# Deformable-convolution kernel: row products one block ahead, column shifts from DMA to VectorE

## What was changed

1. The row products run one block ahead: those of block 0 are done in the opening of the stage, group n does those of block n+1, and the last group does none. The shifts and offsets of block n are done within group n, so nothing of them is left behind the last group.
2. The column shifts of the 256-channel offsets are done by VectorE as they already were for 64 channels: `side_shifts` reads the rows from PSUM and makes one multiplication and six multiply-adds into `T3`. ScalarE's row copy, the 7 transfers and `TP3` fall away.
3. ScalarE's normalization of block n+2 moves to taps 0 and 1 of a group; the copy of it into the tile for the table's transposes is an operation of its own (`side_tile`), at taps 5 and 6, with its own semaphore.
4. In the first group of a 256-channel stage ScalarE's copies of table tiles out of PSUM (`side_copy3`) run at taps 1 and 2 instead of 2 and 3.

```diff
@@ -152,9 +152,7 @@
         BASE3 = off.f32(NT, O3)
-        WP = W + 6
-        T3 = off.f32(CHUNK, parts=7 * O3)
-        TP3 = off.f32(8 * WP, parts=7 * O3)
+        T3 = [off.f32(CHUNK, parts=7 * O3)]
         OFF3 = off.f32(NT, O3)
...
@@ -470,24 +467,11 @@
                     table_writes(0, n + 1, stage, table, cc)
-                    if cc == C:
-                        column_shifts()
                     keep_residual(b, n)
-                if cc == C:
-                    column_shifts()
                 keep_residual(b, NCH - 1)
                 sp.wait_ge(ts_free[0], 16 * 8)
                 sp.wait_ge(spilled[0], 16 * NCH)
                 sp.sem_inc(spilled[0], -16 * NCH)
-
-            def column_shifts():
-
-                sp.wait_ge(rows_copied, 1)
-                sp.sem_inc(rows_copied, -1)
-                for kx in range(7):
-                    at = slice(kx * O3, (kx + 1) * O3)
-                    sp.dma_start(T3[at, :].rearrange("q (y x) -> q y x", x=W),
-                                 TP3[at, :].rearrange("q (y x) -> q y x", x=WP)[:, :, kx:kx + W]).then_inc(shifted_in, 16)
             def fetch_residual(b):
...
@@ -726,9 +702,6 @@
             meet()
-            pool.memset(TP3, 0.0).then_inc(pool_step, 1)
-            pool.wait_ge(pool_step, 1)
-            pool.sem_inc(pool_step, -1)
             inverse_root(grs[:, :])
@@ -996,17 +969,6 @@
                 last.then_inc(off_ready, 1)
-            def side_shifted3():
-
-                pe.wait_ge(shifted_in, 16 * 7)
-                pe.sem_inc(shifted_in, -16 * 7)
-                pe.wait_ge(side_bank, 1)
-                pe.sem_inc(side_bank, -1)
-                for t in range(4):
-                    last = mm(ps[:, 5, t * O3:(t + 1) * O3], T3[:, t * 128:(t + 1) * 128],
-                              sel3_s[:, 7:7 + O3], start=True, stop=True)
-                last.then_inc(off_ready, 1)
-
             def side_shifts_done():
@@ -1021,10 +983,13 @@
                 last.then_inc(h1_ready, 1)
+            def side_normal_done(count):
+
+                pe.wait_ge(stage_ready, count)
+                pe.sem_inc(stage_ready, -count)
+
             def side_table2():
-                pe.wait_ge(stage_ready, 1)
-                pe.sem_inc(stage_ready, -1)
                 pe.wait_ge(side_bank, 1)
@@ -1041,8 +1006,8 @@
                 if part == 0:
-                    pe.wait_ge(stage_ready, CH)
-                    pe.sem_inc(stage_ready, -CH)
+                    pe.wait_ge(ns_ready, CH)
+                    pe.sem_inc(ns_ready, -CH)
                 pe.wait_ge(side_bank, 1)
@@ -1099,32 +1064,35 @@
                     last.then_inc(e_ready, 1)
-                def beside(n, q, first, ahead, last):
+                def beside(n, q, ahead, last):
                     if side == 64:
                         if q == 0 and not last:
                             side_table2()
                         if q == 1 and ahead:
                             side_conv1(n + 2)
-                        if q == (1 if last else 2):
-                            if not first:
-                                side_shifts_done()
-                                side_shifted(T2[0], 3, O2, sel2_s)
-                            side_rows2(n)
+                        if q == 2:
+                            side_shifts_done()
+                            side_shifted(T2[0], 3, O2, sel2_s)
+                            if ahead:
+                                side_normal_done(1)
+                            if not last:
+                                side_rows2(n + 1)
                     else:
                         if q < 2 and not last:
                             side_table3(q)
-                        at = 1 if last else 2
-                        if q == at and not first:
+                        if q == 2:
                             side_shifts_done()
-                            side_shifted3()
-                        if at <= q < at + 2:
-                            side_rows3(1, n, range(7 * (q - at), 7 * (q - at + 1)))
-
-                def four(n, first=False, ahead=True, last=False):
+                            side_shifted(T3[0], 7, O3, sel3_s)
+                            if ahead:
+                                side_normal_done(CH)
+                        if q >= 2 and not last:
+                            side_rows3(1, n + 1, range(7 * (q - 2), 7 * (q - 1)))
+
+                def four(n, ahead=True, last=False):
                     for q in range(4):
-                        beside(n, q, first, ahead, last)
+                        beside(n, q, ahead, last)
                         if not (last and q == 3):
@@ -1133,22 +1101,22 @@
                     side_conv1(0)
+                    side_normal_done(1)
                     side_table2()
                     side_conv1(1)
+                    side_normal_done(1)
+                    side_rows2(0)
                 else:
                     side_table3(0)
                     side_table3(1)
+                    side_normal_done(2 * CH)
+                    side_rows3(1, 0, range(14))
                 summed(0, 0, begins=True)
-                four(0, first=True)
+                four(0)
                 with pe.Fori(1, NCH - 2) as n:
                     four(n)
                 four(NCH - 2, ahead=False)
                 four(NCH - 1, ahead=False, last=True)
-                side_shifts_done()
-                if side == 64:
-                    side_shifted(T2[0], 3, O2, sel2_s)
-                else:
-                    side_shifted3()
             def products256(side, new_weights=False):
@@ -1184,39 +1152,40 @@
                     tap(g, k)
-                def beside(n, k, first, last):
+                def beside(n, k, ahead, last):
                     if k < 2 and not last:
                         side_table3(k)
-                    at = 1 if last else 2
-                    if k == at and not first:
+                    if k == 2:
                         side_shifts_done()
-                    if k == 6 and not first:
-                        side_shifted3()
-                    if at <= k < at + 7:
-                        side_rows3(side, n, range(2 * (k - at), 2 * (k - at + 1)))
-
-                def nine(g, first=False, last=False):
+                        if ahead:
+                            side_normal_done(CH)
+                    if k == 4:
+                        side_shifted(T3[0], 7, O3, sel3_s)
+                    if k >= 2 and not last:
+                        side_rows3(side, n + 1, range(2 * (k - 2), 2 * (k - 1)))
+
+                def nine(g, ahead=True, last=False):
                     for k in range(KK):
                         if side is not None:
-                            beside(g, k, first, last)
+                            beside(g, k, ahead, last)
                         staged_tap(g, k, last and k == KK - 1)
                 if side is not None:
                     side_table3(0)
                     side_table3(1)
+                    side_normal_done(2 * CH)
+                    side_rows3(side, 0, range(14))
                 transposes(0, 0)
                 if new_weights:
                     pe.wait_ge(wd_loaded, 16)
                     pe.sem_inc(wd_loaded, -16)
-                nine(0, first=True)
-                with pe.Fori(1, NCH - 1) as g:
+                nine(0)
+                with pe.Fori(1, NCH - 2) as g:
                     nine(g)
-                nine(NCH - 1, last=True)
-                if side is not None:
-                    side_shifts_done()
-                    side_shifted3()
+                nine(NCH - 2, ahead=False)
+                nine(NCH - 1, ahead=False, last=True)
             meet()
@@ -1367,10 +1336,26 @@
                 at = chunk(n)
-                af(NS3[:, half, :], INNER[b][:, half, at], ACT.Relu,
-                   scale=gsc[:, half:half + 1], bias=gbi[:, half:half + 1])
                 af(INNER[b][:, half, at], INNER[b][:, half, at], ACT.Relu,
                    scale=gsc[:, half:half + 1], bias=gbi[:, half:half + 1]).then_inc(stage_ready, 1)
+
+            def side_tile(b, n, half):
+                af(NS3[:, half, :], INNER[b][:, half, chunk(n)], ACT.Copy).then_inc(ns_ready, 1)
+
+            def side_opening(b):
+
+                for n in range(2):
+                    for half in range(CH):
+                        at = chunk(n)
+                        if n == 0:
+                            af(NS3[:, half, :], INNER[b][:, half, at], ACT.Relu,
+                               scale=gsc[:, half:half + 1], bias=gbi[:, half:half + 1]).then_inc(ns_ready, 1)
+                        af(INNER[b][:, half, at], INNER[b][:, half, at], ACT.Relu,
+                           scale=gsc[:, half:half + 1], bias=gbi[:, half:half + 1]).then_inc(stage_ready, 1)
+                for part in range(2):
+                    side_copy3(part)
+                for half in range(CH):
```

(89 more changed lines are left out.)

## The program it belongs to

```python
x = _L0_conv_ref(x, ...)   # group norm and attention with 4 heads
x = _L1_conv_ref(x, ...)   # adds a position code
x = _L2_conv_ref(x, ...)   # 1x1 conv to 64 channels, deformable 3x3 conv, 1x1 conv back, residual
x = _L3_conv_ref(x, ...)   # two times: group norm, relu, deformable 3x3 conv at 256 channels; then + x

def deform_conv(x, dw, pw, pwb, w, b):
    f = lax.conv_general_dilated(x, dw, (1, 1), 'SAME', feature_group_count=C, dimension_numbers=dn)  # 7x7
    off = lax.conv_general_dilated(f, pw, (1, 1), 'SAME', dimension_numbers=dn)                       # 18 offsets
    off = (off + pwb[None, :, None, None]) * OFFSET_SCALE
    ...
    py = yy[None, None] + ky[None, :, None, None] + off[:, :, 0]
    px = xx[None, None] + kx[None, :, None, None] + off[:, :, 1]
    sampled = bilinear_gather(x, py, px)      # four corners, weighted
    out = jnp.einsum('bckhw,ock->bohw', sampled, w.reshape(O, C, KK))
    return out + b[None, :, None, None]
```

## Where the time went without the edit

| what | value |
|---|---|
| time, median of 3 runs | 5673.94 us (5672.44 to 5676.39) |
| time of the profiled execution | 5669.95 us |
| its span in the trace | 5668.2 us |
| busy over the span: PE, DVE, ACT, POOL | 90%, 71%, 41%, 56% |

### Profiler output for the unedited kernel

How to read it: one execution, slowest core, us unless ns; L and a number is a source line. 1 busy time by engine, 2 the same in 40 slices (tenths; PEclk the granted TensorE clock), 3 DMA queues, 4 the chain that set the end, 5 groups by cost and what they waited for, 6 DMA issues and landing times. The chain is left out here.

```text
span 5668.2 us, 75917 instructions
## 1 busy us (share of the span) xinstructions
PE 5075.3 (90%) x23148; PEld 2371.7 (42%) x23148; DVE 4010.8 (71%) x6610; ACT 2315.8 (41%) x4208; POOL 3194.0 (56%) x2820
## 2 busy tenths in 40 slices
PE   7999999999899999999978868859996996999688
PEld 3333333333433333333347656635543553554344
DVE  4888888884588888888333332237866785787798
ACT  2444444443244444444211111125544553555455
POOL 0666666664066666666447757626645563664675
PEclk9999999999999999999978879879998997999899
DMA  2000000001000000000134435549978997998998
GB/s 71 1 1 1 1 1 1 1 1 49 13 1 1 1 1 1 1 1 1 43 91 127 123 112 163 150 167 390 377 297 313 381 388 276 388 390 335 363 410 358
DMA packets 354547, 820.52 MB, mean 145 GB/s; under 512 B 104366, under 2 KB 171828, under 8 KB 354030
## 3 DMA queue, kind: packets, MB, share of 16 engines
q0 software_dynamic: 193536, 679.59, 31.8%
q1 hardware_dynamic: 160750, 137.65, 7.5%
HBM read 708.40 MB, written 100.43 MB: 143 GB/s over the span
## 5 line engine op out<-in xcount | busy, mean ns | idle before, releaser
L662 POOL TENSOR_TENSOR arena<-arena 128x512 f32<-128x512 f32 x960 | 1406.9, 1465 | 828.3 <-ACT arena L1296 763.8
L1296 ACT ACTIVATE arena<-ps 128x1024 f32<-128x1024 f32 x1024 | 1049.6, 1025 | 1239.4 <-PE ps L843 1209.9
L1827 DVE TENSOR_REDUCE arena<-ps 128x2 f32<-128x1024 f32 x1024 | 1243.0, 1214 | 347.5 <-PE ps L817 347.4
L714 POOL DMA_INDIRECT arena<-corners,arena x1152 | 1092.6, 948 | 685.2 <-issue 299.1
L2059 DVE SCALAR_TENSOR_TENSOR ps<-arena,ps 128x256 f32<-128x256 f32 x2304 | 955.8, 482 | 350.2 <-DVEq L2053 339.7
L1171 PE MATMUL ps<-arena 128*128 128x512 f32 x2304 | 1046.8, 598 | 0.2
L843 PE MATMUL ps<-arena 64*128 64x512 f32 x4096 | 1046.0, 589 | 0.0
L856 PE MATMUL ps<-arena 128*64 128x512 f32 x4096 | 991.4, 605 | 0.0
L1849 DVE TENSOR_TENSOR arena<-arena 128x512 f32<-128x512 f32 x960 | 888.5, 926 | 62.5 <-ACT arena L1296 62.1
L698 POOL DMA_INDIRECT arena<-corners,arena x576 | 545.9, 948 | 299.4 <-issue 245.7
L1483 ACT ACTIVATE ps<-arena 128x256 f32<-128x256 f32 x1152 | 497.2, 470 | 403.7 <-DMA arena<-corners,arena 193.5
(11 more groups left out here) (161 smaller groups left out, 3706.4 us busy)
## 6 DMA issues: line engine op xcount, KB each, us to landing
corners<-arena SPq DMA_DIRECT2D x256, 256.0 KB
arena<-corners,arena POOLq DMA_INDIRECT x1728, 8.9
img<-in_x SPq DMA_DIRECT2D x8, 1024.0 KB, 9.3
corners<-arena SPq DMA_DIRECT2D x128, 64.0 KB, 2.2
arena<-arena SPq DMA_DIRECT2D x224, 36.0 KB
arena<-in_wd SPq DMA_DIRECT2D x2, 2304.0 KB, 8.7
between<-img SPq DMA_DIRECT2D x4, 1024.0 KB, 5.9
arena<-between SPq DMA_DIRECT2D x4, 1024.0 KB, 9.5
```

The lines of the kernel that those rows point to most:

```text
L662: pool.tensor_tensor(SUMS[u % 2][:, 0, :], SUMS[u % 2][:, 0, :], P[n % 4][:, 0, :], ALU.add).then_inc(sum_a, 1)
L714: pool.indirect_dma_start(G3[4 * k + t].rearrange("p a c -> p (a c)"), None, table256[b], bass.IndirectOffsetOnAxis(ap=IS3[:, k, t:t + 1], ...
L1296: af(P[n % 4].rearrange("p h q -> p (h q)"), ps[:, 2 * (n % 2):2 * (n % 2) + 2, :].rearrange("p h q -> p (h q)"), ACT.Exp, scale=float(D) ...
L1827: v.tensor_reduce(mxp[i % 2][:, :, j], ps[:, 4:6, :], AX.X, ALU.max).then_inc(mx_done, 1)
```

## Forecast, written ahead of the run

TensorE was taken to set the pace in the three 256-channel stages with side work, 404.77 of 427 us busy. Terms: 32 + 24 - 12 + 10 - 4 = 50 us faster; likeliest 5624 us, range 5598 to 5654.

## On the chip

Faster: a run takes 1.7% less time than it did.

The changed kernel takes 5574.85 us (median of 4 runs, 5574.09 to 5576.45) against 5673.19 us of the kernel before beside it: ratio 0.9828, with a 95% interval of 0.9811 to 0.9845. The two traces differ by 95.3 us (spans 5668.2 and 5572.9 us).

What follows compares the result with a forecast made beforehand.

Steps and rivals of the forecast that it cites:

- The 64-channel stages end with a similar, shorter tail: End of the 64-channel stages: a tail similar to but shorter than the 256-channel one goes, gaining 10 us together.
- The transfers leave the end of the 256-channel stages: End of three 256-channel stages: copy, seven transfers and shifted product leave, gaining 10.7 us per stage, 32 us for three.
- The last group gains 8 us each: Last group of three 256-channel stages: nine taps without side work gain about 8 us, 24 us for three.
- The opening costs 4 us each: Opening of three 256-channel stages: added row products mostly hide, ScalarE's copy blocks one tap earlier; 4 us each, minus 12.
- Seven shifts per block cost 4 us in all: VectorE's new shifts: they stay under TensorE's share, as VectorE runs ahead by most of a tap; cost 4 us in all.
- The estimate of the burst's length: VectorE's seven shifts per block: about 5.2 us, by the 0.737 us of a 504-wide one.

## Afterwards

### Why the prediction was wrong

The prediction said 5624 us, 50 us faster; 5574.85 us was measured, 98 us faster than the 5673.19 us beside it. The direction held. Its steps, one by one:

1. **"The 64-channel stages end with a similar, shorter tail: 10 us together." This is the step that failed.** They gained 71.7 us, 64.9 in the second of them, where the part of what lies behind the last group is 4.6 us. The prediction looked for the effect in the three 256-channel stages, which gave 23 of the 98 us. It counted nothing for the steady groups of this stage, and gave no reason. Here the six middle groups, the eight without the first and the last, fell from 312.9 to 269.7 us. The cause: TensorE's transposes for the table write to PSUM bank 5, and the offsets of the shifted product lay there until VectorE had added them, behind the residual and the statistics; one step later ScalarE's copy of the rows delayed the same bank. TensorE waited 18.1 us in all at these transposes, and behind the waits the clock was lower, so that the same 1560 matmuls were busy 273.6 us at a granted clock of 0.90 and 247.5 us at 0.99 after.

   Two parts of the change take these waits away, each about half of the 43 us. The first is one line that the prediction doesn't mention, VectorE's addition of the offsets at the third step instead of the fourth. Moved alone in the old kernel it gave 19 us, and its middle groups took 293.6 us; moved back in the changed kernel it cost 17 us, 21.3 us in the middle groups, with the wait back at 2.34 us and the clock at 0.95. The second is that the transfers and the row copy are gone: with this and the offsets early, but the old order of the row products, the groups were at 273.6 us. With the last wait of 0.7 us, the one behind ScalarE's normalization, taken away too, they were at 270.6.

2. **The last groups of the 64-channel stages were not counted.** In the second stage it lost its row products and a wait of 7.90 us for the transferred tile, and fell from 50.3 to 30.5 us. With VectorE's shifts and the early offsets, but the old order of the row products, it took 47.5 us, so most of this, about 17 us, belongs to the row products one block ahead. In the first stage the last group fell from 43.3 to 36.8 us, nearly all of the 6.8 us gained there, and what lies behind it stayed at 6.6 and 6.5 us.

3. **The transfers leave the end of the 256-channel stages, a gain of 10.7 us each.** Right: 10.8, 10.7 and 12.1 us. It was credited to the order of the row products and the replaced transfers together; with the transfers replaced and the old order of the row products kept, what lay behind the last output was already 2.1 to 4.3 us.

4. **The last group gains 8 us each.** Right: 8.0, 7.7 and 7.7 us. With VectorE's shifts but the old order of the row products these groups still took 52.1 us, so it was the row products, as forecast.

5. **The opening costs 4 us each.** Too low: 6.5, 7.4 and 6.0 us. The row products did hide. In one opening they ended at 4213.3 us, and TensorE stood 9.74 us waiting until 4229.87 us, as the copy of the table tile began 55.2 us behind the start of the stage, against 54.9 before, when it stood 9.09 us. By the timeline it costs time that ScalarE waits there a tap earlier, ahead of the work of the next tap; this is not shown, as no run undid this part alone.

6. **Seven shifts per block cost 4 us in all.** Mis-sized: the middle groups alone grew by 4.1, 3.8 and 5.8 us, and with six of the seven shifts left out the three stages were 31 us shorter, in a single run. The estimate of the burst's length was good (0.74 and 4.58 us, 5.3 against 5.2). That it would hide in VectorE's lead was not. In the old order of the row products and of ScalarE's work the same shifts left the middle groups within 1.5 us of before; that what went with the transfers paid for them there is likely but not shown. Why they cost more in the changed kernel is open.

The forecasts of the three 256-channel stages together were 40 us and 23 were measured; the other two stages gave 62 us more than the 10 forecast. The two parts of the change have very different worth: VectorE's shifts with the offsets a step earlier make 80 us by themselves. The row products ahead and ScalarE's new order add what is left: 21.9 us in the second 64-channel stage and 5.5 us in the first, less 12 us that they lose in the 256-channel stages (491.7, 494.4, 493.2 against 487.6, 491.8, 487.9 us). Against the old order the openings there take 5.4 to 6.7 us more and the middle groups 5.2 to 6.9 more, which together outweighs the 7.5 us that the last group gains.

### What to carry to other kernels

Before costing a side task, list for every stage which shared buffer it holds and who frees it behind what: a small result that waits in a PSUM bank behind unrelated work of an in-order engine can stop TensorE once a group. Where TensorE sets the pace, price such a wait at its length plus the slower clock behind it. In the six middle groups these were 17 and 26 us between the two kernels; for the early offsets alone they were 9.5 and 10.5 us, for the offsets put back late 11.5 and 9.5. And look for the next wait behind the one that is removed: the early offsets alone gave 19 us; with the table tile copied ahead of the rows as well it was 21, as TensorE then waited for the transferred tile; and only with the transfers, the row copy and the wait for the normalization gone too had the six middle groups lost 42 of their 43.

### What the runs showed of the hardware

In one stretch of this kernel the granted clock fell behind short waits. In the middle groups of the old kernel, where TensorE was busy 273.6 of 313 us and waited at most 2.7 us at a time, it was 0.90; in one window of 7 us behind a wait of 2.46 us 0.59, in one without a wait for bank 5 1.00. The same 32 matmuls took 6.14 us behind that wait and 3.73 us elsewhere, and the 14 row products 7.93 us behind a wait of 1.58 us and 6.27 us elsewhere. The Trainium skill, "TensorE: Matmul & The Clock Gate", section "A second HAM failure mode: psum-queue depth-cycling", describes this for a kernel that cycles through PSUM banks: frequent small idle times between groups of matmuls let the clock swing between its two levels, and the throughput falls although the median matmul has its full-clock length. By that rule the traces agree: the median corner sum took 275 ns in both kernels, and the granted clock was 0.90 before, 0.95 with one wait put back, and 0.99 with no wait left at the table transposes.

The length of a wait alone does not tell whether the clock falls. The 24 or 25 waits of 0.9 us before the last product of a step stand in every one of these versions, and in the changed kernel they left the clock at 0.99. In the old kernel with the offsets early, half of them were followed, four matmuls or about 0.7 us later, by a wait for bank 5, and what came then varied: behind such a second wait of 0.77 us the 32 sums took 5.36 us in one group and 3.74 us in another.

```profile
3486.89 0.62 PE L1051 MATMUL ps<-ident_s,arena 128*128 128x128 f32 x4 [0.77 <-PEq L1047]
3487.35 5.36 PE L1072 MATMUL ps<-ident_s,arena 128*128 128x128 f32 x32
...
3527.06 0.63 PE L1051 MATMUL ps<-ident_s,arena 128*128 128x128 f32 x4 [0.77 <-PEq L1047]
3527.53 3.74 PE L1072 MATMUL ps<-ident_s,arena 128*128 128x128 f32 x32
```

A lower clock stood in the first 64-channel stage too. In its middle groups it was 0.84 in both kernels, before and then after, and they took 270.8 and 272.7 us. TensorE's corner sums waited there for VectorE, 10.4 and 14.0 us in all, and VectorE 168.4 and 157.9 us for gathered data. No run changes these waits, so what the lower clock costs there is not shown.

```profile
2962.00:3233.00 271.00, 235.10 (x1425) 190.91 (x1424) 101.14 (x143) 39.63 (x112) 205.19 (x217) 0.84 0.45 128
```

```profile
2960.00:3233.00 273.00, 233.82 (x1426) 188.95 (x1424) 103.36 (x143) 39.64 (x112) 206.32 (x219) 0.84 0.45 128
```
